# Attention with relative positions: the maximum rows set on the chip's engines, steps that hold both heads of a pair, other lags

**Profile.** The page is one execution under the profiler, slowest core; times in us unless marked ns, Lnnn a source line. Parts: engine busy times, 40 slices in busy tenths (PEclk is TensorE's granted clock), DMA queues, the critical chain, the costliest instruction groups (busy, mean ns, idle before and its releaser), DMA issues. The chain is left out here.

```text
span 7703.8 us, 142167 instructions
## 1 busy us (share of the span) xinstructions
PE 6318.9 (82%) x44672; PEld 3048.4 (40%) x44672; DVE 4658.7 (60%) x7823; ACT 4032.1 (52%) x5618; POOL 4534.8 (59%) x4753
## 2 busy tenths in 40 slices
PE   5787877588888888888888888888888888888566
PEld 3444444233334333333333333333334333343344
DVE  6888888555555555555555554555555555454899
ACT  4555555255555555555555555555555555555333
POOL 3444444466666666666666666666666666665677
PEclk9999999778888888888888888888888888888788
DMA  1222222366566656565656565566556566565322
GB/s 53 77 67 83 67 79 71 112 193 194 189 192 197 189 192 191 189 194 189 198 185 191 192 191 191 186 193 197 191 191 197 189 198 188 187 196 159 98 91 78
DMA packets 839494, 1233.40 MB, mean 160 GB/s; under 512 B 74032, under 2 KB 784756, under 8 KB 839028
## 3 DMA queue, kind: packets, MB, share of 16 engines
q1 hardware_dynamic: 839028, 1226.00, 50.0%
HBM read 635.31 MB, written 589.82 MB: 159 GB/s over the span
## 5 line engine op out<-in xcount | busy, mean ns | idle before, releaser
L1071 DVE TENSOR_REDUCE at_mx_sb<-at_mx 128x1 f32<-128x512 f32 x4096 | 2670.3, 687 | 2534.9 <-PE at_mx L1144 1812.6
L981 POOL TENSOR_TENSOR at_tab<-at_tab,at_one 128x384 f16<-128x384 f32 x2048 | 1693.9, 827 | 1927.8 <-ACT at_tab L996 1927.3
L1001 ACT ACTIVATE at_p<-at_st 128x1024 f32<-128x1024 f32 x2048 | 2097.1, 1024 | 677.1 <-PE at_st L1113 581.7
L996 ACT ACTIVATE at_tab<-at_tab_bank 128x384 f32<-128x384 f32 x2048 | 1001.4, 489 | 1867.6 <-PE at_tab_bank L1155 1861.6
L983 POOL TENSOR_TENSOR at_tab<-at_tab,at_tab 128x384 f16<-128x384 f32 x2048 | 1872.3, 914 | 160.9
L1132 PE MATMUL at_mx<-at_k,at_q 54*128 54x512 f16 (+3 forms) x5376 | 1645.7, 374 | 92.6 <-DVE at_mx_sb L1071 77.9
L1104 PE MATMUL at_st<-at_q,at_k 55*128 55x512 f16 (+3 forms) x5376 | 1407.0, 366 | 195.7 <-issue 161.9
L1155 PE MATMUL at_tab_bank<-at_wt,at_q 50*128 50x384 f16 x2048 | 763.7, 373 | 541.8 <-DMA at_q<-scr_far 536.3
L1173 PE MATMUL at_o<-at_p,at_v 128*32 128x512 f32 x8192 | 1171.5, 658 | 0.2 <-ACT at_p L1001 0.2
L1113 PE MATMUL at_st<-at_ident_h,at_pos 128*128 128x128 f16 x11264 | 1122.8, 242 | 0.0
L1113 PEld LDWEIGHTS at_st<-at_ident_h,at_pos 128*128 128x128 f16 x11264 | 926.5, 111 | 115.6 <-issue 28.1
(11 more groups left out here) (179 smaller groups left out, 6178.3 us busy)
## 6 DMA issues: line engine op xcount, KB each, us to landing
scr_tab<-at_tab SPq DMA_DIRECT2D x1024, 448.0 KB, 4.7
at_pos<-scr_tab SPq DMA_DIRECT2D x1024, 448.0 KB, 3.9
at_k<-scr_k SPq DMA_DIRECT2D x768, 64.0 KB, 3.2
scr_v<-pj_vp SPq DMA_DIRECT2D x32, 1024.0 KB, 5.3
at_v<-scr_v SPq DMA_DIRECT2D x128, 256.0 KB, 2.7
pj_xl<-in_x SPq DMA_DIRECT2D x32, 512.0 KB, 6.0
scr_x<-pj_xb SPq DMA_DIRECT2D x32, 512.0 KB, 3.0
at_q<-scr_q SPq DMA_DIRECT2D x256, 64.0 KB
```

The lines of the kernel that those rows point to most:

```text
L981: pool.tensor_tensor(part[:, 0:TW], src[:], one[:].to_broadcast([P, TW]), ALU.mult).then_inc(tab_hi, 1)
L996: act.activation(tab32[u % T32][:], tab_bank[:, 0:TW], ACT.Identity).then_inc(tab_taken, 1)
L1001: act.activation(pt[s % PTS][:], st[s % 2][:], ACT.Exp).then_inc(exp_done, 1)
L1071: dve.tensor_reduce(mx[i // NT][:, kh, col:col + 1], mx_bank[kh][:], AX_X, ALU.max, negate=True)\
```

**Timings so far.**

| what | value |
|---|---|
| median of three runs | 7694.12 us (7687.57 to 7702.89) |
| profiled execution, its span | 7705.6 us, 7703.8 us |
| busy: TensorE, VectorE, ScalarE, GpSimd | 82%, 60%, 52%, 59% |
| 3000 to 4000 us: TensorE busy, granted clock, DMA share | 860.64 us, 0.84, 0.60 |
| exponentials in 3000 to 4000 us (16 a pair) | 362, so 44.2 us a pair |
| granted clock in 3506 to 3518 us, in 3532 to 3546 us | 1.00, 0.62 |

**Reference program.**

```python
qkv = (x @ Wqkv.T + bqkv).reshape(b, s, h, 3 * hd)
content = jnp.einsum('bhik,bhjk->bhij', q, k) / scale
offsets = jnp.clip(idx[None, :] - idx[:, None], -w, w) + w      # w = 128
rp = jnp.einsum('bhik,rk->bhir', q, Wr) + br
pos = jnp.take_along_axis(rp, jnp.broadcast_to(offsets, (b, h, s, s)), axis=-1)
attn = jax.nn.softmax(content + pos, axis=-1)
out = jnp.einsum('bhij,bhjk->bhik', attn, v)
```

**Modification.** The maximum rows are put by TensorE, one column of maxima at a time, into the row of the table bank that has the partition of the maximum row, and VectorE adds them onto that row of the queries; a factor of the row is 1 on the other side. The rows are laid out anew for that (the maximum row now at partition 32 of its 64), so all products run over 55 rows. A step of scores is now one half of the queries for both heads, where it was all queries of one head; a step of maxima is one half of the keys for both heads. Tables begin 4 steps into a pair, where it was 2, and maxima run 3 steps ahead, where it was 5.

```diff
-TLAG = 2
-MLEAD = 5
+TLAG = 4
+MLEAD = 3
...
+ROW_MAX = 2 * HD
+ROW_LO = ROW_MAX + 1
+ROW_ONE = ROW_LO + HD
+ROW_FAR = ROW_ONE + 2
+ROWS = ROW_FAR + 4
...
+        TURNS = (STEPS // 2 - MLEAD, STEPS - MLEAD)
...
-            def load_mrow(n, slot, h):
-                sp.wait_ge(mrow_copied, n * 2 + h + 1)
-                for hh in range(HP):
-                    r = hh * HB + R_MAX
-                    sp.dma_start(qs[slot][r:r + 1, h * CH:(h + 1) * CH],
-                                 mrow[h][hh * NT:(hh + 1) * NT, :]).then_inc(mrow_loaded[h], 16)
...
-            def copy_mrow(n, h):
+            def set_mrow(n, slot, h):
+
                 dve.wait_ge(mrow_ready, n * 2 + h + 1)
-                wait_pos(dve, mrow_loaded[h], n * 32)
-                dve.tensor_copy(mrow[h][:], tab_bank[0:HP * NT, 0:P]).then_inc(mrow_copied, 1)
+                for hh in range(HP):
+                    r = hh * HB + ROW_MAX
+                    row = qs[slot][r:r + 1, h * CH:(h + 1) * CH]
+                    dve.tensor_tensor(row, tab_bank[r:r + 1, :], row, ALU.add).then_inc(mrow_set, 1)
...
-                    if s == 4 and on[1]:
-                        copy_mrow(n + 1, 0)
+                    if s in TURNS and on[1]:
+                        set_mrow(n + 1, (j + 1) % NSL, TURNS.index(s))
...
-            def scores_main(n, slot, s, half):
-
-                jt, hh = s // HP, s % HP
-                if half == 0:
-                    if s == 0:
-                        pe.wait_ge(mrow_loaded[0], n * 32 + 32)
-                        pe.wait_ge(mrow_loaded[1], n * 32 + 32)
-                    wait_pos(pe, exp_done, n * STEPS + s - 1)
-                r0, r1 = hh * HB, hh * HB + K_SC
+            def scores_main(n, slot, s):
+
+                jt, half = s // 2, s % 2
+                if s == 0:
+                    pe.wait_ge(mrow_set, n * 4 + 4)
+                wait_pos(pe, exp_done, n * STEPS + s - 1)
                 i0, i1 = half * NT, (half + 1) * NT
...
                 for at, (v, ia, ib) in enumerate(runs):
-                    mm = pe.matmul(st[s % 2][:, ia * P:ib * P], ks[slot][r0:r1, v, jt * P:(jt + 1) * P],
-                                   qs[slot][r0:r1, ia * P:ib * P], start=(at == 0), stop=True, skip_group_check=True)
+                    for hh in range(HP):
+                        r0, c0 = hh * HB, hh * CH - i0 * P
+                        mm = pe.matmul(st[s % 2][:, c0 + ia * P:c0 + ib * P], ks[slot][r0:r0 + ROWS, v, jt * P:(jt + 1) * P],
+                                       qs[slot][r0:r0 + ROWS, ia * P:ib * P], start=(at == 0), stop=True, skip_group_check=True)
...
+            def maxima_main(n, slot, w, gen):
+
+                i, kh = w // 2, w % 2
...
+                for at, (v, ja, jb) in enumerate(runs):
+                    for hh in range(HP):
+                        if at == 0:
+                            wait_pos(pe, mx_done, n * 2 * STEPS + 2 * w + hh - 1)
+                        r0 = hh * HB
+                        mm = pe.matmul(mx_bank[hh][:, (ja - j0) * P:(jb - j0) * P], qs[slot][r0:r0 + ROWS, i * P:(i + 1) * P],
+                                       ks[slot][r0:r0 + ROWS, v, ja * P:jb * P], start=(at == 0), stop=True, skip_group_check=True)
...
-                pe.matmul(tab_bank[0:HP * NT, 0:P], mneg[h][:], ident_h[:], start=True, stop=True).then_inc(mrow_ready, 1)
+                for t in range(NT):
+                    for hh in range(HP):
+                        r = hh * HB + ROW_MAX
+                        mm = pe.matmul(tab_bank[r:r + 1, t * P:(t + 1) * P], mneg[h][:, hh * NT + t:hh * NT + t + 1], ident_h[:],
+                                       start=True, stop=True, skip_group_check=True)
+                mm.then_inc(mrow_ready, 1)
...
                     if on[0]:
-                        scores_main(n, j % NSL, s, 0)
-                        scores_main(n, j % NSL, s, 1)
-                    if on[dm]:
-                        maxima_main(pm, (j + dm) % NSL, um, 0, gen(dm))
+                        scores_main(n, j % NSL, s)
                     if on[dt]:
-                        if s in (4, 12) and on[1]:
-                            pe.wait_ge(mrow_copied, (n + 1) * 2 + s // 8 + 1)
+                        if s - 1 in TURNS and on[1]:
+                            pe.wait_ge(mrow_set, (n + 1) * 4 + 2 * TURNS.index(s - 1) + 2)
                         table(pt_, (j + dt) % NSL, ut, gen(dt))
                     if on[dm]:
-                        maxima_main(pm, (j + dm) % NSL, um, 1, gen(dm))
-                        maxima_near((j + dm) % NSL, um)
+                        maxima_main(pm, (j + dm) % NSL, wm, gen(dm))
+                        maxima_near(pm, (j + dm) % NSL, wm)
+                    if s in TURNS and on[1]:
+                        turn_maxima(n + 1, TURNS.index(s), pt_ * STEPS + ut + 1 if on[dt] else npairs * STEPS)
                     if on[0]:
                         scores_near(j % NSL, s)
```

More of the change, by code:

```diff
@@ L60 @@
 R_MAX = R_FAR + 4
-K_TAB, K_MAXP, K_SC = R_FAR, R_MAX, R_MAX + 1
+ROW_MAX = 2 * HD
[3 more added lines that the diff above has]
+ROWS = ROW_FAR + 4
 def dram(t, offset, ap):
@@ L802, in attend @@
         mneg = [m.sb(f"at_mneg{i}", [P, HP * NT], F16) for i in range(2)]
-        mrow = [m.sb(f"at_mrow{i}", [HP * NT, P], F16) for i in range(2)]
         w32 = m.sb("at_w32", [P, TW])
@@ L815, in attend @@
         (blank, one_set, c_loaded, zeros_written, rows_set, ident_set, wt_split, wt_loaded, tab_ready, tab_taken,
-         tab_hi, tab_lo, mx_done, mneg_done, mrow_ready, mrow_copied, st_ready, exp_done, av_done, o_copied,
+         tab_hi, tab_lo, mx_done, mneg_done, mrow_ready, mrow_set, st_ready, exp_done, av_done, o_copied,
          out_ready, rden_done, att_done, att_stored) = m.sems(
              "blank one_set c_loaded zeros_written rows_set ident_set wt_split wt_loaded tab_ready tab_taken "
-             "tab_hi tab_lo mx_done mneg_done mrow_ready mrow_copied st_ready exp_done av_done o_copied "
+             "tab_hi tab_lo mx_done mneg_done mrow_ready mrow_set st_ready exp_done av_done o_copied "
              "out_ready rden_done att_done att_stored")
@@ L822, in attend @@
         q_loaded, k_loaded, v_loaded = [m.sems(" ".join(f"{n}_loaded{i}" for i in range(NSL))) for n in "qkv"]
-        mrow_loaded = m.sems("mrow_loaded0 mrow_loaded1")
         tab_written, pos_loaded = [m.sems(" ".join(f"{n}{c}" for c in range(TGS))) for n in ("tab_written", "pos_loaded")]
@@ L857, in _ @@
         def _(sp):
-            sp.wait_ge(blank, 3)
+            sp.wait_ge(blank, 4)
             sp.dma_start(ident[:], a["ident"]).then_inc(c_loaded, 16)
@@ L861, in _ @@
                 r = hh * HB
-                sp.dma_start(sel[r + R_ONE:r + R_MAX + 1, :], a["sel"]).then_inc(c_loaded, 16)
-                sp.dma_start(w32[r + R_ONE:r + R_FAR, :], a["br_pad"].unsqueeze(0).to_broadcast([2, TW])).then_inc(c_loaded, 16)
+                sp.dma_start(sel[r + ROW_ONE:r + ROWS, :], a["sel"][0:R_MAX - R_ONE, :]).then_inc(c_loaded, 16)
+                sp.dma_start(sel[r + ROW_MAX:r + ROW_LO, :], a["sel"][R_MAX - R_ONE:R_MAX - R_ONE + 1, :]).then_inc(c_loaded, 16)
+                sp.dma_start(w32[r + ROW_ONE:r + ROW_FAR, :], a["br_pad"].unsqueeze(0).to_broadcast([2, TW])).then_inc(c_loaded, 16)
                 sp.dma_start(w32[r:r + 2 * HD, :], dram(a["wr_pad"], 0, [[TW, HD], [0, 2], [1, TW]])).then_inc(c_loaded, 16)
-                sp.dma_start(w32[r + 2 * HD:r + 3 * HD, :], a["wr_pad"]).then_inc(c_loaded, 16)
+                sp.dma_start(w32[r + ROW_LO:r + ROW_ONE, :], a["wr_pad"]).then_inc(c_loaded, 16)
             sp.dma_start(dram(scr["tab"], 0, [[TR, P], [P * TR, HP * NTI], [1, P - 1]]),
@@ L871, in _ @@
             for hh in range(HP):
-                for w, r0, r1 in ((w_hi, 0, 2 * HD), (w_lo, 2 * HD, 3 * HD), (w_hi, R_ONE, R_ONE + 1), (w_lo, R_ONE + 1, R_FAR)):
+                for w, r0, r1 in ((w_hi, 0, ROW_MAX), (w_lo, ROW_LO, ROW_ONE), (w_hi, ROW_ONE, ROW_ONE + 1), (w_lo, ROW_ONE + 1, ROW_FAR)):
                     sp.dma_start(wt[hh * HB + r0:hh * HB + r1, :], w[hh * HB + r0:hh * HB + r1, :]).then_inc(wt_loaded, 16)
@@ L883, in load_q @@
                                  dram(scr["q"], n * pair + hh * S, [[HP * S, HD], [part, 2], [1, S]])).then_inc(q_loaded[slot], 16)
-                    sp.dma_start(qs[slot][r + 2 * HD:r + 3 * HD, :],
+                    sp.dma_start(qs[slot][r + ROW_LO:r + ROW_ONE, :],
                                  dram(scr["q"], n * pair + hh * S, [[HP * S, HD], [1, S]])).then_inc(q_loaded[slot], 16)
-                    sp.dma_start(qs[slot][r + R_FAR:r + R_FAR + 4, :],
+                    sp.dma_start(qs[slot][r + ROW_FAR:r + ROWS, :],
                                  dram(scr["far"], n * (HP * S) + hh * S, [[nb * HEADS * S, 4], [1, S]])).then_inc(q_loaded[slot], 16)
@@ L894, in load_k @@
```

(97 more changed lines are left out.)

**Predicted.** SyncE's in-order write, landing and read rounds were taken to fill almost the whole 44.2 us pair. The 3.1 us table wait could go, uneven steps costing TensorE perhaps 1 us: about 2.4 us net, times 128, 310 us, hence 7385 us (7150 to 7640).

**After the run.** Run time stayed within half a per cent, up by 0.41%.

The changed kernel takes 7723.45 us (7720.33 to 7755.49, six runs) against 7699.3 us for the kernel before, measured again beside it. The ratio is 1.0041, with a 95% interval of 1.0024 to 1.0059: 0.4% slower, where 4% less was forecast.

What follows compares the result with a forecast made beforehand.

Steps and rivals of the forecast that it cites:

- TensorE's stops: Attention stage: TensorE waits for query rows and at first scores, 5.6 us a pair; removal not expected to pay fully.
- the 126 us counted as stops: TensorE's waits per 1000 us: 90.9 for query rows at a pair's first table, 27.3 + 7.8 at first scores.
- the 3.1 us a pair in which SyncE waited for GpSimd's tables: SyncE's table groups in attention: this wait, 66.8 + 3.3 us in 1000, was what could go.
- the sum: Attention stage: forecast net gain of about 2.4 of 44.2 us a pair, times 128, 310 us.
- a fixed 4.7 us: SyncE's table writes: each lands 4.7 us after issue, so a round takes some 5.4 us and eight make 43.
- the removed small DMAs: SyncE's DMAs of maximum rows: issued in the shadow of a landing, so removal frees little; no size given.
- TensorE alone as the limit: Attention stage: if only TensorE bounded it, 7 to 9 us a pair, 900 us or more, would go; not expected.
- The way to a slower kernel: Uneven steps and VectorE turns hold TensorE 0.5 us per two steps; SyncE waits about 1 us more a pair; 7820 us; slower 0.09.

**Why the prediction was wrong.**

The main cause: SyncE set the time of the attention stage before the change and after it, and what the change took out of SyncE's loop came back there as longer waits for landings. For each of eight table groups of a pair SyncE writes the table, waits until the write has landed, and reads the windows, in program order; that is a round. The eight rounds take 43.83 us of a pair before and 44.23 us after. The proof is one edit that touches only this: with the windows read two rounds after the write, where it was one, the kernel before fell from 7736.84 to 7123.65 us, and SyncE's waits for landings from 454 to 6 us in 1000. The same edit on the changed kernel gave 7029.67 us, from 7723.45 us.

- *That TensorE's stops, though 5.6 us a pair, would not pay when removed, because SyncE's rounds fill the pair.* Right on the pay: TensorE did its work faster (busy 800.82 us in 1000 after 860.64, granted clock 0.90 after 0.84) and stood idle for the rest. Query rows still came late: TensorE waited 67.8 us for them in 1000, where it had been 90.9. With the tables 4 steps into a pair, and nothing else changed, the kernel before lost that wait (0.5 us) and gained no time either: 7790.07 us against 7736.84. Of the 126 us counted as stops, 27.3 at the first scores were read as a wait for the maximum rows; the profile shows no releaser for them, only 7.8 us were such a wait, and the changed kernel still has 29.1 us of them there and 33.2 at a table.
- *That the 3.1 us a pair in which SyncE waited for GpSimd's tables could go.* This step failed, and with it the sum, which counted 2.4 us a pair of it as gain. The wait went (70.1 to 6.9 us in 1000) but came back as waits for landings (453.7 to 601.6). Over a pair the writes left 2.41 us sooner behind their reads, and the next reads followed 2.83 us later behind the writes. The two are not added on one path: a write that waited for its table left when the read before it had less still to do, and landed faster. In the fifth of a pair's eight rounds, where the wait had been longest, the write left 2.02 us after the read, 1.67 us before that read had landed, and the next read followed 3.57 us later; after the change it leaves 0.53 us behind, 3.35 us before the read has landed, and the next read follows after 4.64 us. So 1.49 us of wait removed gave 0.42 us. Over all writes of the kernel before, read and write together took 5.0 to 5.4 us whether the write left 0.54 us behind the read (and landed 4.81 us later), 1.75 us (3.28) or 2.28 us (3.03); only where it left later still were the two longer (3.45 and 2.89 us). I took a landing as a fixed 4.7 us, which is the median over writes that mostly follow straight behind a read.
- *That the removed small DMAs would free little, having been issued in the shadow of a landing.* Right: they cost SyncE 2.76 us of issue a pair, and this too turned into wait. In 1000 us the 63 us of the GpSimd wait and some 62 us of issue (22.6 pairs by 2.76) go, the other issues take some 20 us less, and the landings' wait grows by 148.
- *That with TensorE alone as the limit 7 to 9 us a pair, 900 us, would go.* Too large by far, as far as the runs show. With the windows read a round later in both kernels the change is worth 94 us (7123.65 to 7029.67), 0.7 us a pair. Most of the stops had been SyncE's lateness: loosening the loop alone cut the wait for query rows from 90.9 to 26.2 us in 1000. The 94 us go with TensorE's granted clock, 0.97 where it is 0.92 without the change, and not with fewer stops: TensorE shows no work for 117 us in 1000, without the change for 86.
- *The way to a slower kernel: uneven steps hold the tables, and SyncE waits for them.* Not what happened in the changed kernel, where SyncE waits only 6.9 us in 1000 for tables. With the tables of the changed kernel put back to 2 steps into a pair SyncE waited 85 us for them, and the kernel took 7865.48 us, 1.67% more than the kernel before. The loss lies in the second round of a pair, which took 1.4 us more than in the kernel before (the whole pair 1.2 us); there the longest waits followed a stop of TensorE at the first step of the loop, and not the uneven steps.

On a DMA's length the Trainium skill, in "DMA: Bandwidth & Descriptors", section "Anatomy of one DMA — SWDGE (gpsimd) path", gives a fixed part of about 2 us, most of it the receipt of the last byte, plus the bytes at 436 GB/s. For 448 KB that is an estimate of 3.1 us by this page, which states it for GpSimd's path; here SyncE issued. The trace agrees for a write that leaves two or more microseconds behind a read (median 2.92 us over the 98 such writes of the kernel before), and not for one that leaves at most 0.6 us behind it (mean 4.81 us over 619).

What remains is the 0.4% itself, and its cause stays open. The two profiled executions differ by 50 us, the medians by 24, so some of what the rounds show is spread between executions. In the profiles it lies in the third and fourth of the eight rounds, which took 0.76 us more, and in part in the first, sixth and seventh, 0.36 us more, while the second and the fifth took 0.73 us less. With nothing changed but the tables begun 4 steps into a pair, the kernel before lost 0.67%, also with hardly a wait for tables, and there the third and fourth round took 1.27 us more; but the changed kernel with its tables put back to 2 steps did not return to the time before. The key, value and attention transfers next to these rounds are not the whole of it: in two of the three pairs of a turn of the loop the fourth round of the changed kernel averages 5.36 and 5.33 us, in the third pair 6.36. What differs there was not tried.

**What to carry to other kernels.**

An engine that issues DMAs in order can be the limit while it is never "busy": add up its issues and its waits for its own transfers over one period, and compare with the period, before crediting any saving on a compute engine. A wait in front of a transfer and the wait for that transfer's landing are not two terms of a sum where the transfer follows another: here a write that left later behind a read landed faster, one for one up to some 2 us. The cure is more distance in program order between a write and the wait for it, which here was one number and 7.9%.

**What the runs showed of the hardware.**

A write of 448 KB issued at most 0.6 us behind a read of 448 KB landed after 4.81 us on average, one issued 1.5 to 2 us behind it after 3.28 us, and one issued over 3 us behind it after 2.89 us (kernel before), on DMA engines whose share was 0.60. With the windows read a round later the same engines ran at 0.69 in the kernel before and 0.70 in the changed one. TensorE stops for 2 to 5 us at the first step of a loop over three pairs, with no releaser in the profile (in 1000 us 57.1 us in 16 stops where it cost the most). Where such a stop falls is one of the differences between 1.67% and 0.41% more time than before. The trace points to the loading of TensorE's own instructions: in the changed kernel a packet of the profile's kind "instruction" starts inside 77 of the 78 such stops of over 1 us from 1700 to 6900 us, where some 27 would by chance, and the stop ends 2.2 to 3.6 us after it. No run varied it, so this is likely and not shown.
